# The second token chunk's expert weights: spread by TensorE matmuls instead of reloaded by DMA

**Trace summary.** One profiled execution on the slowest core, in us unless ns is written; L12 is line 12 of the kernel. 1 busy time (PEld: TensorE's weight loads), 2 busy tenths in 40 slices (PEclk: granted clock), 3 DMA queues, 4 the chain that ended last, 5 costly groups with the idle time before them and its releaser, 6 DMA issues.

```text
span 281.9 us, 6296 instructions
## 1 busy us (share of the span) xinstructions
PE 268.9 (95%) x2499; PEld 205.3 (73%) x2499; DVE 215.4 (76%) x363; ACT 164.5 (58%) x249; POOL 201.2 (71%) x153
## 2 busy tenths in 40 slices
PE   6898899999999999999999999999999999878994
PEld 6786677676777869676777876786886697656782
DVE  5999774969668698739499983899969897945553
ACT  2756976555666954455465335654645466746882
POOL 2357989878698697567679774548677577845992
PEclk9999999999999999999999999999999999999999
DMA  6990000000070000404500000240001700018101
GB/s 205 342 310 2 0 3 0 2 0 2 5 150 2 0 2 0 151 2 102 128 0 2 2 0 2 76 78 2 0 2 43 261 1 0 3 21 279 38 2 37
DMA packets 13230, 15.94 MB, mean 57 GB/s; under 512 B 1345, under 2 KB 9985, under 8 KB 12945
## 3 DMA queue, kind: packets, MB, share of 16 engines
q1 hardware_dynamic: 12928, 15.41, 18.8%
q10 hardware_dynamic: 272, 0.13, 0.2%
HBM read 14.93 MB, written 0.61 MB: 55 GB/s over the span
## 4 chain that ended last, share of the span: by engine, by line
PE 72%; POOL 12%; DVE 6%; issue 5%; ACT 3%; DMA 1%; POOLq 1%; DVEq 0%; ACTq 0%
PE ps L525 20%; PE ps L544 19%; POOL w_split L1447 10%; PE ps L444 8%; PE ps L445 7%; PE ps L446 6%; PE ps L589 4%; PE ps L565 3%; PE ps L450 2%; POOL rstd L1353 1%; DMA cT_all<-ctx_in 1%; DVE e_buf L1291 1%; ACT xT_all L797 1%; ACT e_buf L834 1%; DVE stats L1007 1%
## 5 line engine op out<-in xcount | busy, mean ns | idle before, releaser
L1363 POOL TENSOR_TENSOR half_sum<-e_buf 128x512 f32<-128x512 f32 x64 | 92.7, 1469 | 40.2 <-DVE e_buf L1068 40.1
L834 ACT ACTIVATE e_buf<-ps 128x1024 f32<-128x1024 f32 x64 | 63.6, 1026 | 55.5 <-PE ps L525 55.5
L1068 DVE TENSOR_SCALAR e_buf<-e_buf 128x1024 f32<-128x1024 f32 x64 | 61.9, 989 | 33.6 <-ACT e_buf L834 33.6
L525 PE MATMUL ps<-q_sb,k_rot 32*128 32x256 f32 x1024 | 64.5, 387 | 0.7 <-ACT q_sb L818 0.7
L525 PEld LDWEIGHTS ps<-q_sb,k_rot 32*128 32x128 f32 x1024 | 49.3, 184 | 14.5 <-issue 10.6
L544 PE MATMUL ps<-e_buf,v_sb 128*64 128x256 f32 x512 | 58.8, 382 | 0.2 <-issue 0.2
L544 PEld LDWEIGHTS ps<-e_buf,v_sb 128*64 128x64 f32 x512 | 35.8, 137 | 21.3 <-issue 5.6
L1447 POOL TENSOR_TENSOR w_split<-e_buf,w_split 128x512 fp32r<-128x512 f32 x31 | 39.6, 1291 | 15.2 <-ACT w_split L966 14.5
L1371 POOL TENSOR_TENSOR key_sum<-half_sum 128x512 f32<-128x512 f32 x30 | 42.3, 1431 | 3.2 <-PE ps L565 2.2
L966 ACT CAST w_split<-e_buf 128x512 fp32r<-128x512 f32 x32 | 19.7, 617 | 11.9 <-DVE e_buf L1291 11.8
L824 ACT COPY v_sb<-ps 128x512 f32<-128x512 f32 x32 | 18.6, 588 | 10.4 <-PE ps L446 8.8
(11 more groups left out here) (143 smaller groups left out, 477.0 us busy)
## 6 DMA issues: line engine op xcount, KB each, us to landing
o_scaled<-recips SPq DMA_DIRECT2D x6, 512.0 KB, 6.1
w_ffn_raw<-w_t SPq DMA_DIRECT2D x2, 1024.0 KB, 5.3
w_ffn_raw<-shares SPq DMA_DIRECT2D x8, 256.0 KB, 3.9
e_buf<-shares SPq DMA_DIRECT2D x8, 256.0 KB, 5.7
cT_all<-ctx_in SPq DMA_DIRECT2D x1, 768.0 KB, 8.2
e_buf<-wk SPq DMA_DIRECT2D x1, 512.0 KB, 4.1
e_buf<-wq SPq DMA_DIRECT2D x1, 512.0 KB, 4.9
e_buf<-wv SPq DMA_DIRECT2D x1, 512.0 KB, 6.1
```

The costliest lines, as they stand in the source:

```text
L525: ins = mm(bank(h)[:, (kt % 2) * NQ:(kt % 2 + 1) * NQ], k_rot[rows, n % 2, half, kt * P:(kt + 1) * P], q_sb[rows, n % 2, half, :], start=( ...
L834: nc.scalar.activation(e_at(n, r)[:, 2 * i:2 * i + 2, :, :].rearrange("p h k q -> p (h k q)"), flat(ps[i][:, :, :]), ACT.Exp, scale=SCALE) ...
L1068: v.tensor_scalar(e, e, E_MIN, E_MAX, ALU.max, ALU.min).then_inc(clip_done, 1)
L1363: ins = nc.gpsimd.tensor_tensor(half_sum[:, r, heads, :], e[:, heads, 0, :], e[:, heads, 1, :], ALU.add)
```

**Timings so far.**

- median of 3 runs: 284.73 us (283.95 to 284.88)
- the profiled execution: 283.95 us, its span 281.9 us
- PE busy: 268.9 us (95%)
- VectorE, ScalarE, GpSimd busy: 215.4, 164.5, 201.2 us
- granted TensorE clock: 0.999
- the multiply by the share, L1291: 685 to 687 ns each, x32
- the gelu, L960: 659 ns each, x32
- GpSimd's subtraction, L1447: 1291 ns each, x31

**Computes.**

```python
x = x + cross_attention(layernorm(x), ctx)          # x: (4, 256, 128), ctx: (4, 512, 128), 16 heads
h = layernorm(x)                                    # 1024 tokens of 128
logits = h @ router_w.T                             # 8 experts
topk_logits, topk_idx = top_k(logits, 2)
combine = zeros((T, 8)).at[rows, topk_idx].add(softmax(topk_logits))
hmid = gelu(einsum('th,efh->etf', h, w1) + b1)      # 8 experts x 256 hidden, exact gelu
y = einsum('etf,ehf->eth', hmid, w2) + b2
out = x + einsum('eth,te->th', y, combine)
```

**Patch.** The shares in DRAM hold chunk 0 alone. For chunk 1 a matmul per expert (`spread_weights`), with a selection matrix as its weights and the transposed combine weights as its moving data, writes the expert's weight to all partitions of a PSUM bank. To free two banks for it, `up` uses two banks in chunk 1 instead of four, and gelu writes to SBUF there. The weights of routing group 1 are worked out and transposed by themselves (steps 6 to 8), and not together with those of group 2. The transposes and the cast of group 2 move from step 15 to step 17. The selection matrix is cast once by VectorE in the last attention unit.

```diff
-THIRD_AT = (5, 3)
-ROUTE_AT = (10, 11, 15)
+THIRD_AT = (5, 8, 3)
+ROUTE_AT = (10, 11, 17)
...
-UP_B, RESULT_B, TURNED_B = (6, 7, 1, 4), (0, 5), (2, 2, 3)
-ROWS_B = {0: 7, 2: 2}
+COMB_B, UP_B, RESULT_B, TURNED_B = (1, 4), (6, 7), (0, 5), (2, 2, 3)
+FIRST_UP_B, ROWS_B = (6, 7, 1, 4), 7
...
 # SyncE
             for e in range(E):
-                sp.dma_start(share(e), shares[0, e].partition_broadcast(P)).then_inc(shares_in[e], 16)
-
-            sp.wait_ge(rows_done, 2)
-            sp.dma_start(shares[1], comb_rows[:, 1, :]).then_inc(shares_stored, 16)
-            sp.wait_ge(shares_stored, 32)
-            for e in range(E):
-                sp.wait_ge(mid_done, 2 * e + 2)
-                sp.dma_start(share(e), shares[1, e].partition_broadcast(P)).then_inc(shares_in[e], 16)
+                sp.dma_start(share(e), shares[e].partition_broadcast(P)).then_inc(shares_in[e], 16)
...
 # TensorE
+            def spread_weights(m):
+                c, e = divmod(m, E)
+                pe.wait_ge(mid_done, max(2 * m - 2, FT - 1))
+                if e == 0:
+                    pe.wait_ge(combT_done, 3)
+                mm(bank(COMB_B[m % 2]), sel_exp[:, e * P:(e + 1) * P], combT[:, c * CH:(c + 1) * CH],
+                   start=True, stop=True).then_inc(cb_filled, 1)
...
-                after(pe, mid_done, n - 3)
-                three(bank(UP_B[n % 4]), w_ffn[:, W1_HI + f * P:W1_HI + (f + 1) * P],
+                if n < FT + 2:
+                    after(pe, mid_done, n - 3)
+                if n > FT + 1:
+                    pe.wait_ge(gelu_done, n - 1)
+                three(bank(UP_B[n % 2] if c else FIRST_UP_B[n % 4]), w_ffn[:, W1_HI + f * P:W1_HI + (f + 1) * P],
...
+                if n % 2 == 0 and f > 0 and c:
+                    spread_weights(n // 2)
...
+                if n == ROUTE_AT[2]:
+                    route(2, 2)
                 if n == SPREAD_AT[1]:
                     for i in (0, 1, 2):
                         spread(i)
                 if n >= LAG:
                     down(n - LAG)
-                if n == ROUTE_AT[2]:
-                    route(2, 2)
+                if n == FT + 1:
+                    spread_weights(E)
...
+                if n == THIRD_AT[1]:
+                    route(1, 2)
...
 # ScalarE
-                nc.scalar.activation(bank(UP_B[n % 4]), bank(UP_B[n % 4]), ACT.Gelu,
+                if n < FT:
+                    dst = src = bank(FIRST_UP_B[n % 4])
+                else:
+                    act.wait_ge(mid_done, n - BUF + 1)
+                    dst, src = act_out[:, n % BUF, :], bank(UP_B[n % 2])
+                nc.scalar.activation(dst, src, ACT.Gelu,
...
+                if n == THIRD_AT[1] + 1:
+                    route(1, 2)
                 if n == ROUTE_AT[2]:
                     route(2, 2)
                 part(n - 1)
...
 # VectorE
+                dve.wait_ge(in_exp, 16)
+                dve.wait_ge(v_filled, 2 * UNITS)
+                v.tensor_copy(sel_exp, exp_raw).then_inc(sel_exp_done, 1)
...
+                else:
+                    dve.wait_ge(cb_filled, n // 2 - E + 1)
+                    v.tensor_tensor(mid[:, n % BUF, :], act_out[:, n % BUF, :], bank(COMB_B[n // 2 % 2]),
+                                    ALU.mult).then_inc(mid_done, 1)
...
+                if n == THIRD_AT[0] + 1:
+                    route(1, "weigh")
+                    route(1, "spread")
-                if n == PROJECT_AT - 1:
+                if n == PROJECT_AT:
                     residual(B - 1)
                     route(2, "stats")
-                if n == PROJECT_AT:
+                if n == PROJECT_AT + 1:
                     route(2, "norm")
```

More of the change, by code:

```diff
@@ L127 @@
 ROUTES = ((0, 2 * QT), (2 * QT, 3 * QT), (3 * QT, TT))
-SHARES = {0: (0, 2 * QT), 2: (2 * QT, TT)}
 PIECES = ((0, CH // P), (CH // P, CH // P + QT), (CH // P + QT, TT))
@@ L167, in build @@
         o_sb = sb("o_sb", [P, 2 * O_GROUPS, NQ])
-        shares = nc.dram_tensor("shares", [CHUNKS, E, CH], F32, kind="Internal").ap()
+        shares = nc.dram_tensor("shares", [E, CH], F32, kind="Internal").ap()
         recips = nc.dram_tensor("recips", [B - 1, HEADS, NQ], F32, kind="Internal").ap()
@@ L244, in build @@
         combT = flat(c_parts[:, 0, :, :])
+        sel_exp = flat(c_parts[:, 1, :, :])
         b2_hi = x_parts[:, 0, 0, 0:D]
         b2_lo = x_parts[:, 0, 1, 0:D]
+        act_out = e_buf[:, 0, 0:BUF * CH].rearrange("p (n t) -> p n t", t=CH)
         mid = e_buf[:, 0, BUF * CH:2 * BUF * CH].rearrange("p (n t) -> p n t", t=CH)
-        comb_rows = flat(key_sum[0:E, 0, :, :]).rearrange("p (c t) -> p c t", t=CH)
+        comb_rows = flat(key_sum[0:E, 0, :, :])[:, 0:CH]
         def share(e):
@@ L346, in build @@
         b2_done = sem("b2_done")
+        sel_exp_done = sem("sel_exp_done")
         w12_hi_done = sem("w12_hi_done")
         w12_lo_done = sem("w12_lo_done")
+        cb_filled = sem("cb_filled")
         rows_turned = sem("rows_turned")
@@ L416, in _ @@
             sp.wait_ge(rows_done, 1)
-            sp.dma_start(shares[0], comb_rows[:, 0, :]).then_inc(shares_stored, 16)
+            sp.dma_start(shares, comb_rows).then_inc(shares_stored, 16)
             sp.wait_ge(shares_stored, 16)
@@ L611, in route @@
                     pe.wait_ge(hn_done, t1)
+                    if r == 2:
+                        pe.wait_ge(combT_done, 2)
                     for i, t in enumerate(tiles):
@@ L621, in route @@
                 if part == 2:
-                    tiles = range(*SHARES[r])
-                    pe.wait_ge(comb_done, r // 2 + 1)
+                    pe.wait_ge(comb_done, r + 1)
                     if r:
@@ L630, in route @@
                         pe.wait_ge(v_done, 2 * UNITS)
-                    for i, t in enumerate(tiles):
-                        ins = turn(bank(ROWS_B[r])[0:E, i * P:], [one1[:, t, :]])
-                    ins.then_inc(rows_turned, 1)
+                        for i, t in enumerate(tiles):
+                            ins = turn(bank(ROWS_B)[0:E, i * P:], [one1[:, t, :]])
+                        ins.then_inc(rows_turned, 1)
             def slot(n):
@@ L726, in down @@
                 if f == 0:
-                    pe.wait_ge(combT_done, c + 1)
+                    pe.wait_ge(combT_done, (1, 3)[c])
                     if c:
@@ L761, in _ @@
             pe.wait_ge(b2_done, 1)
+            pe.wait_ge(sel_exp_done, 1)
             pe.wait_ge(exp_done, 4 * UNITS)
@@ L766, in _ @@
                     up(n)
-                if n == THIRD_AT[1]:
+                if n == THIRD_AT[2]:
                     route(1, 1)
+                if n == ROUTE_AT[2]:
+                    route(2, 2)
                 if n == SPREAD_AT[1]:
@@ L856, in route @@
                 if part == 2:
-                    t0, t1 = SHARES[r]
-                    cols = slice(t0 * P, t1 * P)
-                    act.wait_ge(combT_filled, r // 2 + 1)
+                    act.wait_ge(combT_filled, r + 1)
                     if r == 0:
@@ L863, in route @@
                     copy(combT[0:2 * E, cols], bank(ROUTE_B[r])[0:2 * E, 0:w]).then_inc(combT_done, 1)
-                    act.wait_ge(rows_turned, r // 2 + 1)
-                    act.wait_ge(sums_done, UNITS - 3)
-                    copy(comb_rows[:, r // 2, :], bank(ROWS_B[r])[0:E, :]).then_inc(rows_done, 1)
+                    if r == 0:
+                        act.wait_ge(rows_turned, 1)
+                        act.wait_ge(sums_done, UNITS - 3)
+                        copy(comb_rows, bank(ROWS_B)[0:E, :]).then_inc(rows_done, 1)
             def w12_hi(i):
@@ L1148, in route @@
                                                   idx_f[:, tiles, i:i + 1].to_broadcast([P, n, E]), ALU.is_equal))
-                if part in ("weigh", "spread"):
-                    t0, t1 = SHARES[r]
-                    n, tiles = t1 - t0, slice(t0, t1)
                 if part == "weigh":
@@ L1288, in weigh_mid @@
                 after(dve, mid_lo_done, n - BUF + 1)
-                e = n // 2 % E
-                dve.wait_ge(shares_in[e], 16 * (n // FT + 1))
-                v.tensor_tensor(mid[:, n % BUF, :], bank(UP_B[n % 4]), share(e), ALU.mult).then_inc(mid_done, 1)
+                if n < FT:
+                    dve.wait_ge(shares_in[n // 2], 16)
+                    v.tensor_tensor(mid[:, n % BUF, :], bank(FIRST_UP_B[n % 4]), share(n // 2),
+                                    ALU.mult).then_inc(mid_done, 1)
+                else:
+                    dve.wait_ge(cb_filled, n // 2 - E + 1)
+                    v.tensor_tensor(mid[:, n % BUF, :], act_out[:, n % BUF, :], bank(COMB_B[n // 2 % 2]),
+                                    ALU.mult).then_inc(mid_done, 1)
             def finish(i):
```

**Outcome.** Slower: a run takes 0.87% more time than it did.

The changed kernel takes 286.85 us, the median of 20 executions (285.0 to 288.54), beside 284.24 us for the kernel before, also of 20. The ratio on record is 1.0087, with a 95% interval of 1.0068 to 1.0106: slower by 0.9%.

A forecast was written before the change was run, and what follows sets the result against it. TensorE was taken to set the pace in the feed-forward stage. About 4.1 us removed against 6.2 us added gave 2.1 us slower, so 286.8 us, range 284.3 to 288.8 us.

The forecast's parts named there:

- this wait: Chunk edge: TensorE's first spread matmul waits for ScalarE's late cast; 4 us from chain end, 1.6 us filled, 2.4 us idle.
- Second cause: VectorE's extra chain of weights between steps 6 and 7 makes the last two tiles' routing, and TensorE, some 1.5 us later.
- The added matmuls: TensorE's queue: eight added matmuls of 128x512 to spread the weights, 0.23 us each, 1.8 us.
- small stalls: Allowance of 0.5 us among the additions, with no place named.
- the gain: Removed from TensorE: 2.81 us wait for last weights, 0.87 us from the reload, some 0.4 us of transposes; about 4.1 us.
- The sum: Feed-forward stage, TensorE's time: additions of 6.2 us against about 4.1 us removed, 2.1 us slower.
- The way to the other side: Extra chain fits VectorE's slack, queued TensorE work hides most of the cast's delay: 283.2 us; chance of faster 0.20.

**Why the prediction was right, and where two of its sizes were wrong.**

The forecast was 286.8 us with a range of 284.3 to 288.8 us; measured were 286.85 us against 284.24 us before. The direction and the mechanism hold. The closeness of the two numbers is partly luck: the schedule cost less than forecast, a cost that was not forecast more than made up for it, and the forecast started from 284.73 us, the median of three, where 20 executions gave 284.24 us. The rise was forecast as 2.1 us and measured as 2.6 us.

**Main cause.** Replacing the reload by matmuls put a new link in TensorE's way: the first spread matmul needs ScalarE's cast of the transposed weights, and the change put that cast behind two other casts and two gelus that wait for VectorE. TensorE is idle for 2.27 us. With that cast alone moved two steps up, the kernel took 283.78 us instead of 286.95 us, ahead of the 284.26 us of the kernel before. The forecast had this wait at 2.4 us, as 4 us from the end of VectorE's chain of weights to the matmul, 1.6 us of them filled with other matmuls. Measured were 3.4 us and 1.1 us, so the size came out right by two misses that cancel.

**Second cause.** Working out the weights of the last four tiles in two chains, the first ahead of the last tiles' residual and normalising, set TensorE back by 1.98 us by step 12 of 32 (1.5 us was forecast). The first chain took 2.55 us where an undisturbed one took 1.58 us, since one small addition took 1.25 us beside GpSimd's subtraction. The second, for half the tiles, was no shorter than the single chain before: 3.36 against 3.38 us. With one chain and the old order the kernel took 285.52 us. With the cast moved up as well it took 282.41 us, so the idea of the change is worth 1.85 us, and the two waits turn that gain into the loss.

**The added matmuls.** The eight matmuls that spread the weights were taken at 0.23 us each, 1.8 us together. In the trace the neighbours of a spread matmul start 0.22 to 0.23 us apart (255.06 us, then 255.29 us), so the size holds.

**The wait for the last weights.** The forecast left half a microsecond for small stalls. The largest was 0.74 us: TensorE's queue at the chunk's edge held 2.04 us of steps 16, 12 and 17, and the chain of the last weights ended that much later.

**What was mis-sized: the gain.** The forecast took about 4.1 us as removed: 2.81 us of waiting for the weights, 0.87 us for the reload, 0.4 us of transposes. There was more. Before, behind the wait for the reload, the last matmul of down for step 16 started 0.52 us behind its neighbour instead of 0.23 us:

```profile
257.63 0.40 PE L737 MATMUL ps<-w_split,w_ffn 128*128 128x512 f32 x1
...
258.15 0.50 PE L743 MATMUL ps<-w_split,w_ffn 128*128 128x512 f32 x1
```

Later the transposes of the first result took about half a microsecond longer than after (1.05 us between the matmuls on either side, against 0.59 us). From step 20 to the last matmul the kernel before needed 21.26 us and the changed one 21.53 us, though the latter has six more spread matmuls, 1.36 us; so 1.1 us of small waits vanished there. I read them as echoes of the reload's wait; no run takes them apart. The gain was then about 5.2 us. The costs read from the trace, 1.8, 1.98, 2.27 and 0.74 us, are 6.8 us, and the difference of 1.6 us fits the net loss at full clock, 1.5 us (spans of 281.9 and 283.4 us). The sum had 2.1 us.

**What was missed: the clock.** The sum spoke of full clock only. Of 20 executions 16 had a mean granted clock of 0.994 or less, and they took 286.57 us or more where the four others took 285.00 to 285.54 us. A trace of such an execution shows the clock at 1.00 up to 254 us and at 0.50 between 256 and 258 us, behind TensorE's idle stretch. The kernel before has a low clock in 13 of 19 executions, but it costs some 0.4 us: in the one that was traced, the steps ran up to 1.65 us late, but TensorE was about to wait 0.87 us for the reloaded shares anyway, the slow matmuls filled that wait, and the last matmul came 0.70 us late (278.08 against 277.38 us). In the changed kernel TensorE sets the pace from there to the end, so nothing takes the loss up: between the traces at low and at full clock step 20 starts 1.36 us later and the last matmul 1.39 us later (280.27 against 278.88 us), and the medians are 1.6 us apart. Full clock gives 1.25 us of the difference between the kernels (285.29 against 284.04 us), the dearer low clock about the other half of the 2.6 us.

The Trainium skill, "TensorE: Matmul & The Clock Gate", section "Part 1: The HAM clock gate", states that the gate follows how busy the engine has been recently and that the two levels are 1.2 and 2.4 GHz. The traces agree: in each of the three that were taken at a mean clock of 0.994 the lowest stretch reads 0.50 and lies behind an idle stretch of 2.25 to 2.85 us. With the cast moved up, and the longest wait there 0.7 us, ten of ten executions stayed at 0.997 or above, and with both edits four of four at 0.999 or above; with one chain alone, where a wait of 2.25 us stayed, eight of ten were at 0.994 or below.

**The way to the other side** was an extra chain within VectorE's slack and a cast hidden behind queued work. Neither held: the chain came up against GpSimd, and the queued 2.04 us were used up 0.74 us before the chain's end, so that little but one step's down (0.68 us) was left to hide the cast. The price put on that way, 283.2 us, lay outside the range that was given, and the kernel with both waits repaired came in under it, at 282.41 us.

**What to carry to other kernels.**

When a slow transfer is replaced by a short instruction on the engine that sets the pace, follow every hand-off that feeds the new instruction and ask where each stands in its engine's queue: here one small cast behind four instructions cost more than all eight added matmuls. An idle stretch of TensorE is to be counted with what the clock may take behind it, and that depends on whether a later wait can take it up. Before counting a removed wait by its own length, look at the steps behind it for waits that it caused.

**What the hardware showed that was not expected.**

- An idle stretch of 2.25 to 2.85 us of TensorE is followed by a low granted clock in most executions (0.50 in the three traces of such) and by no such fall in others of the same kernel: the first profiled executions of both kernels have such a stretch and stay at 1.00. What decides between them was not tried.
- The same fall in clock costs 0.4 us in one kernel and 1.6 us in the other, by what lies behind it.
- A VectorE addition of 128x16 elements took 1.25 us when it began at 234.27 us, with GpSimd's subtraction running from 234.20 to 235.49 us, and 0.17 us when GpSimd was idle. Two more small operations of the last chain took 1.20 and 1.00 us in the same way (at 247.29 and 248.73 us), each ending with GpSimd's subtraction or a few hundredths of a us behind it, but a reciprocal of 128x2 at 248.53 us, with the subtraction running, took 0.17 us. So not every VectorE operation is held up; the three that were took what was left of GpSimd's instruction, not their own time.
